# First loads in GpSimd's queue, last feed-forward weights asked for by GpSimd, gates in two parts

**Trace summary.** How to read it: one execution, slowest core, us unless ns; L and a number is a source line. 1 busy time by engine, 2 the same in 40 slices (tenths; PEclk the granted TensorE clock), 3 DMA queues, 4 the chain that set the end, 5 groups by cost and what they waited for, 6 DMA issues and landing times.

```text
span 2796.2 us, 57777 instructions; the slowest of 8 cores (2766.8 to 2796.2 us)
## 1 busy us (share of the span) xinstructions
PE 2720.9 (97%) x18052; PEld 1581.9 (57%) x18052; DVE 1524.7 (55%) x3544; ACT 1039.9 (37%) x2166; POOL 390.3 (14%) x796
## 2 busy tenths in 40 slices
PE   5999999999999999989999999999999999998999
PEld 4666666666655544434466666666666555443444
DVE  6566777666677644421124566666666775442211
ACT  5575666444455412100004554444444543120000
POOL 0011011111111000124311111001110100001432
PEclk9999999999999999999999999999999999999999
DMA  9265565564655587776633232222221257779453
GB/s 273 66 132 117 125 138 125 92 93 71 94 78 123 165 218 210 184 214 193 193 75 55 41 57 34 34 41 41 41 41 26 36 160 195 198 195 206 145 160 121
DMA packets 262610, 335.81 MB, mean 120 GB/s; under 512 B 176176, under 2 KB 176304, under 8 KB 251952
## 3 DMA queue, kind: packets, MB, share of 16 engines
q1 hardware_dynamic: 215376, 170.96, 26.0%
q0 software_dynamic: 21312, 85.53, 17.8%
q10 hardware_dynamic: 25632, 75.62, 7.5%
HBM read 284.41 MB, written 92.27 MB: 135 GB/s over the span
## 4 chain that ended last, share of the span: by engine, by line
PE 89%; DMA 4%; DVE 4%; issue 2%; SPq 1%; ACT 0%; DVEq 0%; ACTq 0%; POOL 0%; POOLq 0%
PE pp L1084 31%; PE pp L1080 15%; PE pp L1007 14%; PE pp L1025 13%; PE pz L1141 7%; PE ps L1156 7%; DMA zTt<-xm1t 2%; DMA xb4t<-x 1%; PE pp L1031 1%; PE pz L1046 1%; DMA out<-cx0t 1%; DMA cx0t<-x2d 1%; DVE x2r0t L786 0%; DMA x2d<-x2r0t 0%; DVE bs1t L741 0%
## 5 line engine op out<-in xcount | busy, mean ns | idle before, releaser
L1084 PE MATMUL pp<-xnTt,wqt 128*128 128x512 bf16 x2048 | 517.4, 379 | 0.0
L1084 PE MATMUL pp<-xnTt,wkt 128*128 128x512 bf16 x2048 | 517.1, 379 | 0.0
L1080 PE MATMUL pp<-wvt,xnTt 128*128 128x256 bf16 x4096 | 511.9, 273 | 3.4 <-DMA wvt<-wv 3.4
L1025 PE MATMUL pp<-wft,zTt 128*128 128x512 bf16 x2048 | 467.4, 382 | 29.5 <-DVE cx0t L797 25.3
L1007 PE MATMUL pp<-wot,zTt 128*128 128x512 bf16 x2048 | 458.1, 379 | 6.0 <-DVE x2r0t L786 4.6
L1080 PEld LDWEIGHTS pp<-wvt,xnTt 128*128 128x128 bf16 x4096 | 398.6, 98 | 71.2 <-issue 4.0
L1025 PEld LDWEIGHTS pp<-wft,zTt 128*128 128x128 bf16 x2048 | 200.2, 98 | 273.4 <-issue 38.7
L1007 PEld LDWEIGHTS pp<-wot,zTt 128*128 128x128 bf16 x2048 | 197.5, 98 | 232.2 <-issue 9.4
L1084 PEld LDWEIGHTS pp<-xnTt,wqt 128*128 128x128 bf16 x2048 | 198.8, 98 | 180.3
L1084 PEld LDWEIGHTS pp<-xnTt,wkt 128*128 128x128 bf16 x2048 | 198.2, 98 | 181.0
L952 DVE TENSOR_SCALAR sp0t<-ps 128x512 f32<-128x512 f32 (+3 forms) x384 | 221.0, 576 | 124.1 <-PE ps L1156 92.1
(11 more groups left out here) (220 smaller groups left out, 2947.3 us busy)
## 6 DMA issues: line engine op xcount, KB each, us to landing
wvt<-wv POOLq DMA_DIRECT2D x16, 1024.0 KB, 9.2
wqt<-wq POOLq DMA_DIRECT2D x32, 512.0 KB, 5.3
wkt<-wk POOLq DMA_DIRECT2D x32, 512.0 KB, 5.9
wot<-wobd SPq DMA_DIRECT2D x32, 512.0 KB, 7.1
x2d<-x2r0t ACTq DMA_DIRECT2D x16, 1024.0 KB, 7.1
x2d<-x2r1t ACTq DMA_DIRECT2D x16, 1024.0 KB, 6.5
xq0t<-x SPq DMA_DIRECT2D x8, 1024.0 KB, 6.4
xq1t<-x SPq DMA_DIRECT2D x8, 1024.0 KB, 6.3
```

Source lines behind the costliest of these rows:

```text
L1025: e.matmul(pp[:, :], B["zT"][:, z:z + 128], B["wf"][:, og * 8192 + dc * 512:og * 8192 + (dc + 1) * 512], start=(dc == 0), stop=False)
L1080: r = e.matmul(pp[:, 0:256], B["xnT"][:, o:o + 128], B["wv"][:, dc * 256:(dc + 1) * 256], start=(dc == 0), stop=(dc == NDC - 1))
L1084: r = e.matmul(pp[:, :], B["w" + kind][:, dc * DH:(dc + 1) * DH], tokens, start=(dc == 0), stop=(dc == NDC - 1))
```

**Starting point.**

| quantity | value |
|---|---|
| time, median of 3 runs | 2806.34 us (2799.14 to 3247.81) |
| profiled execution: its own time / span of its slowest core | 2797.73 us / 2796.2 us |
| spans of the eight cores | 2766.8 to 2796.2 us |
| TensorE matmuls busy | 2720.9 us (97%) |
| VectorE / ScalarE / GpSimd busy | 1524.7 / 1039.9 / 390.3 us |
| chain that ended last: PE / DMA / DVE | 89% / 4% / 4% |

**Task.**

```python
def layernorm(x): return (x - mean(x)) / sqrt(var(x) + 1e-5)

x = x + attn(layernorm(x))     # x: 16 sequences x 2048 tokens x 2048, f32
x = x + ffn(layernorm(x))

def attn(y):                   # 16 heads of 128, causal, with ALiBi
    q, k, v = y @ Wq.T, y @ Wk.T, y @ Wv.T
    scores = clip(q @ k.T / sqrt(128), -1024, 1024) + alibi
    return softmax(scores) @ v @ Wo.T

def ffn(y):                    # one dense product and 8 low-rank experts
    base = y @ W.T + b
    logits = y @ gate_w.T + gate_b
    w, idx = top_k(logits, 2)  # two experts per token
    g = softmax(w)
    return base + sum(g * (lora_B @ (lora_A @ y))[idx])
```

**Modification.** The tiles of x, the identity and the first weights are all asked for by GpSimd, in one queue: x0, identity, x1, x2, wv, x3 to x7, wq, x8, x9, wk, x10 to x15. The first tile is one load in place of four, and SyncE loads the constants in place of ScalarE. VectorE takes the statistics two tiles ahead in place of three for the first four tiles. The loads of the last two quarters of the feed-forward weights move from ScalarE to GpSimd, behind its sums of chunks 3 and 7. The gates' work on VectorE is cut in front of the wait for the exponential; its second part runs one chunk later.

```diff
+FIRST_WEIGHTS = {2: "wv", 7: "wq", 9: "wk"}
...
 def sync_program(e, B, D_, S):
-    for k in range(4):
-        e.dma_start(B["xb0"][:, k * 512:(k + 1) * 512],
-                    D_["x"].ap()[0][0][:, k * 512:(k + 1) * 512]).then_inc(S[f"xp{k}"], 16)
-    for i in range(1, NT):
-        if i >= XB:
-            e.wait_ge(S["ap"], i - XB + 1)
-        e.dma_start(B[f"xb{i % XB}"][:, :], D_["x"].ap()[0][i]).then_inc(S[f"xl{i % XB}"], 16)
+    e.dma_start(B["cst"][:, :], D_["cst"].ap()).then_inc(S["cst"], 16)
+    e.dma_start(B["gb"][:, :], D_["gb"].ap()).then_inc(S["cst"], 16)
...
+def load_first_weights(e, B, D_, S, names=("wv", "wq", "wk")):
+    for w in names:
         e.dma_start(B[w][:, :], D_[w].ap()[0].rearrange("p c o -> p (c o)")).then_inc(S[w], 16)
+
+def load_x(e, i, B, D_, S):
+    if i >= XB:
+        e.wait_ge(S["ap"], i - XB + 1)
+    e.dma_start(B[f"xb{i % XB}"][:, :], D_["x"].ap()[0][i]).then_inc(S[f"xl{i % XB}"], 16)
...
 def pool_program(e, B, D_, S):
-    e.dma_start(B["idb"][:, :], D_["idf"].ap()).then_inc(S["cstb"], 16)
-    for k in range(2):
-        e.memset(ones_columns(B, k), 1.0).then_inc(S["ones"], 1)
-    for k in range(4):
-        e.wait_ge(S[f"xp{k}"], 16)
-    load_first_weights(e, B, D_, S, early=True)
+    e.memset(B["gt"][:, 176:177], 0.0).then_inc(S["warm"], 1)
+
+    for i in range(NT):
+        load_x(e, i, B, D_, S)
+        if i == 0:
+            e.dma_start(B["idb"][:, :], D_["idf"].ap()).then_inc(S["cstb"], 16)
+        if i == 5:
+            for k in range(2):
+                e.memset(ones_columns(B, k), 1.0).then_inc(S["ones"], 1)
+        if i in FIRST_WEIGHTS:
+            load_first_weights(e, B, D_, S, (FIRST_WEIGHTS[i],))
...
         for c in range(NB):
             add_bias(e, s, c, B, S)
+
+            if c == 3:
+                for b in range(2):
+                    e.wait_ge(S[f"x2s{b}"], 16 * (8 * s + 8))
+                e.wait_ge(S["ap"], ln_second(s, NT - 1) + 1)
+                load_quarter(e, B["wf"], D_["wfb"], 2, S["wfl2"])
+            if c == 7:
+                for b in range(2):
+                    e.wait_ge(S[f"mt{b}"], 16 * (8 * s + 8))
+                e.wait_ge(S["pp_ev"], unit_b(s, NB - 1) + 1)
+                load_quarter(e, B["wf"], D_["wfb"], 3, S["wfl3"])
...
 def scalar_program(e, B, D_, S):
-    e.dma_start(B["cst"][:, :], D_["cst"].ap()).then_inc(S["cst"], 16)
-    e.dma_start(B["gb"][:, :], D_["gb"].ap()).then_inc(S["cst"], 16)
...
-        for b in range(2):
-            e.wait_ge(S[f"x2s{b}"], 16 * (8 * s + 8))
-        e.wait_ge(S["ap"], ln_second(s, NT - 1) + 1)
-        e.wait_ge(S["wfb"], 256)
-        load_quarter(e, B["wf"], D_["wfb"], 2, S["wfl2"])
-        for b in range(2):
-            e.wait_ge(S[f"mt{b}"], 16 * (8 * s + 8))
-        load_quarter(e, B["wf"], D_["wfb"], 3, S["wfl3"])
...
-            gates(e, s, XA_AT[u] // 4, B, S)
+            gates_top(e, s, XA_AT[u] // 4, B, S)
+    if u - 1 in XA_AT and XA_AT[u - 1] % 4 == 3:
+        gates_weigh(e, s, XA_AT[u - 1] // 4, B, S)
...
-    for i in range(3):
+    for i in range(2):
         first_stats(i)
     for i in range(NT):
+
+        if i == 4:
+            first_stats(i + 2)
...
-        if i + 3 < NT:
-            first_stats(i + 3)
+        ahead = 2 if i < 4 else 3
+        if i + ahead < NT:
+            first_stats(i + ahead)
```

More of the change, by code:

```diff
@@ L260 @@
              "mt0", "mt1", "xa_mm", "gate", "gexp", "wx", "wt_mm", "wt_cp", "cst", "cstb", "lag", "fbx0", "fbx1", "fbx2", "fbx3", "fbz", "fba",
-             "xl0", "xl1", "xl2", "xl3", "xl4", "xl5", "xp0", "xp1", "xp2", "xp3", "warm", "xc0", "xc1", "xc2", "xc3", "x2s0", "x2s1",
+             "xl0", "xl1", "xl2", "xl3", "xl4", "xl5", "warm", "xc0", "xc1", "xc2", "xc3", "x2s0", "x2s1",
              "wob", "wfb", "wv", "wq", "wk", "bt",
@@ L669, in gate_exp @@
     m = 4 * s + g
-    e.wait_ge(S["warm"], 1)
+    e.wait_ge(S["warm"], 2)
     e.wait_ge(S["gate"], GATE_N * m + GATE_EXP)
@@ L675, in scalar_program @@
 def scalar_program(e, B, D_, S):
-    e.dma_start(B["cst"][:, :], D_["cst"].ap()).then_inc(S["cst"], 16)
-    e.dma_start(B["gb"][:, :], D_["gb"].ap()).then_inc(S["cst"], 16)
+    e.wait_ge(S["warm"], 1)
+    e.activation(B["gt"][:, 177:178], B["gt"][:, 176:177], AF.Exp).then_inc(S["warm"], 1)
     e.wait_ge(S["cst"], 32)
-    e.activation(B["gt"][:, 176:177], B["cst"][:, CST_EPS:CST_EPS + 1], AF.Exp).then_inc(S["warm"], 1)
     for i in range(NT + 3):
@@ L814, in gate_logits, with gates_top @@
         x.then_inc(S["gate"], 1)
-def gates(e, s, g, B, S):
+G_GL, G_EQ, G_FIRST, G_SECOND, G_REST = 0, 32, 64, 96, 128
+G_M1, G_M2, G_LOW, G_D, G_EX, G_DEN, G_P1 = 160, 164, 168, 172, 176, 180, 184
+def gates_top(e, s, g, B, S):
     gt = B["gt"]
@@ L828, in gates @@
     iota = bass.AP(B["cst"], CST_IOTA8, [[CST_NCOL, P], [0, 4], [1, 8]])
-    gl, eq, first, second, rest = 0, 32, 64, 96, 128
-    m1, m2, low, d, ex, den, p1 = 160, 164, 168, 172, 176, 180, 184
+    gl, eq, first, second, rest = G_GL, G_EQ, G_FIRST, G_SECOND, G_REST
+    m1, m2, low, d = G_M1, G_M2, G_LOW, G_D
     def col(c):
@@ L862, in gates, with gates_weigh, mat, vec @@
     e.tensor_tensor(col(d), col(m2), col(m1), ALU.subtract).then_inc(S["gate"], 1)
+def gates_weigh(e, s, g, B, S):
+    gt = B["gt"]
+    n = GATE_N * (4 * s + g)
+    first, second, ex, den, p1 = G_FIRST, G_SECOND, G_EX, G_DEN, G_P1
+    def mat(c):
+        return bass.AP(gt, c, [[188, P], [8, 4], [1, 8]])
+    def vec(c):
+        return bass.AP(gt, c, [[188, P], [1, 4], [0, 8]])
+    def col(c):
+        return gt[:, c:c + 4]
     e.wait_ge(S["gexp"], 4 * s + g + 1)
@@ L893, in first_stats @@
     def first_stats(i):
-        if i:
-            e.wait_ge(S[f"xl{i % XB}"], 16 * (i // XB + (i % XB > 0)))
+        e.wait_ge(S[f"xl{i % XB}"], 16 * (i // XB + 1))
         for k in range(4):
-            if i == 0:
-                e.wait_ge(S[f"xp{k}"], 16)
             chunk_stats(e, ln_first(0, i), k, B[f"xb{i % XB}"][:, k * 512:(k + 1) * 512], B, S)
-    for i in range(3):
+    for i in range(2):
         first_stats(i)
     for i in range(NT):
+        if i == 4:
+            first_stats(i + 2)
         for g in range(4):
```

**Forecast.** The prediction took TensorE, busy for 97% of the span, to bound the kernel. Its terms, 24 + 5 + 8 + 2 = 39 us, were to bring the median of 2806 us to 2764, between 2744 and 2788.

**After the run.** The kernel now needs 0.77% less time.

The kernel after took 2783.36 us, median of 6 runs (2772.65 to 2891.94), beside 2802.74 us for the kernel before on the same chips. The ratio is 0.9923, with a 95% interval of 0.9902 to 0.9944: 21.6 us of 2802.7. The medians include runs in which one die was held at a lower clock; the ratios leave those out.

What follows compares the result with a forecast made beforehand.

Steps and rivals of the forecast that it cites:

- main term: Both turns to the feed-forward product: GpSimd asking for late weights frees the stores 25 us sooner, saving 24 us waiting, 5 clock.
- Core 6 as the measure of what the stall costs: Whole span: core 6, mostly escaping the stall at the turns, ends at 2766.8 us, 29.4 before core 7.
- The gates, 2 us: Gates' work on VectorE: splitting it takes a few VectorE waits away, 2 us.
- The start, 8 us: Kernel start: one queue in order of need gives first tiles and weights the whole bandwidth; early tiles about 8 us sooner.
- The rival: Second ring round: GpSimd, waiting for the last transpose, delays sums; TensorE stops 10 us more per sequence; about 2820 us, chance 0.02.

**Why the prediction was right in time and direction, and wrong in its main term.**

The forecast was 2764 us: 24 us of waiting and 5 of clock at the two turns to the feed-forward product, 8 at the start and 2 by the gates, 39 us in all (from its median of 2806 us that makes 2767, and no term stands for the last 3 us). Measured were 21.6 us less than the kernel before (ratio 0.9923), the right sign and a little over half the size. The main cause of the gain is the cut of the gates: alone it measured 0.9925 (0.9901 to 0.9948), the whole gain. The forecast had given it 2 us. The move of the weight requests, which was to bring 29 us, brought nothing by itself, so that the total came near is luck.

- **The main term, 24 us of waiting and 5 of clock by moving the weight requests off ScalarE's queue: wrong.** The step that failed was that the stores, freed, would end TensorE's stop. The trace before did show a store held for some 26 us behind eight weight requests, and TensorE waiting for that buffer. It also showed why: the last four requests were themselves waiting for the DMA transpose of the last rows, on that core issued at 2542.04 us and landed 27.4 us later, at 2569.4, and the store went out at 2571.46. What the forecast left out is the wait next in line: chunk 8 needs quarter 2 of the weights before TensorE comes to the held sum, and on that core it already waited 0.88 us for it. With the requests moved and nothing else, the first store went out 5.3 and 5.9 us into the turn in place of 24.6 and 29.3 (mean of the cores), and still the kernel took 1.0034 times as long (1.0018 to 1.005). TensorE's waits for chunk sums fell from 16.0 to 4.6 us, and those for the weights rose from 1.8 to 14.7, all of them for quarter 2. Its requests do not wait for the transpose and were made as early as before, but its last load landed 23.6 and 29.7 us after the first request in place of 14.8 and 20.0. The transpose landed later as well, 20.7 and 27.4 us after its issue in place of 16.0 and 21.4. Why quarter 2 lands later stays open: the freed stores and refills run beside it, and GpSimd asks for it in place of ScalarE; no run separates the two. A slip that changes little: the row of 16 such matmuls at the full clock shows 3.62 us, not 3.45.

- **Core 6 as the measure of what the stall costs: half right.** The forecast took the 29.4 us by which core 6, which mostly escaped the stall, ended before core 7 as the price of the stall. Core 7 itself did gain 36.4 us (2796.2 to 2759.8), near the forecast for it. But the stall strikes different cores from one execution to the next, so the gain of one core is in part chance and the time follows the worst of eight. After the change other cores still ended at 2771 to 2786 us. The forecast said that the slowest core would keep some of its stall, but its sum took nothing off for that.

- **The gates, 2 us: the term that was mis-sized.** VectorE's short chain of gate steps stopped for ScalarE's exponential and held the row and chunk sums behind it: 5.83 us from its first step to the next row sum, 3.40 with the cut. Cutting it did three things: TensorE's waits on row sums went from 4.6 to 1.3 us; the waits for the sum of the fourth chunk buffer, behind the gates of the last rows, from 4.8 to 0.2; and the waits on the first buffer from 11.2 to 6.1. The last came through the transpose: with the gates of rows 8 to 11 alone cut, it landed 8.8 and 15.7 us after its issue in place of 16.0 and 21.4, and the waits on the first buffer fell to 5.4 us; with the gates of rows 12 to 15 alone cut it did not move (16.1 and 20.5), and the fourth buffer's wait went. Together the waits fell by 9.4 on all chunk sums, 3.3 on row sums and 1.8 on weights, 14.5 of the 19.5 us that the mean core gained; the mean granted clock, 0.9968 before and 0.9983 with the cut, accounts for about 4 more (0.0015 of 2784). The residual loads stand behind the transpose of row 14 in SyncE's queue and go out 1.7 and 1.3 us sooner with the cut; that they so clear the way for the last transpose is argued from these times, as no run changed that traffic by itself.

- **The start, 8 us: half the size, and no gain in time that can be measured.** The step that failed was that one queue would bring the early tiles sooner by giving them the whole bandwidth. With the loads alone changed TensorE's wait for the first tile did not fall (15.3 us before, 16.2 after, mean of the cores), while the waits for copies did (8.4 to 1.2); all waits of the stage together went from 27.3 to 23.8 us. The DMA engines were as busy in the first 28 us as before (0.90 and 0.89), at 235 GB/s in place of 219. The first stage ended 4.5 us sooner (103.7 to 99.2), and the time of the kernel did not change measurably (1.001, 0.9976 to 1.0044). The same page of the Trainium skill that says that DMAs of all issuing engines share 16 DMA engines, "DMA: Bandwidth & Descriptors", adds that starting them from several engines saves only issue time. The trace agrees: three issuers before and GpSimd almost alone after kept them about equally busy.

- **What the change left on the table lay for the most part in late weights.** In the whole change TensorE still waited 4.1 us on the mean core for the weights, nearly all for quarter 2. Against the cut of the gates alone, the whole change traded waits for chunk sums (6.6 to 1.2 us) for these (0.0 to 4.1). With the chunks reordered so that the two late quarters are needed 8 chunks later, that wait was 0.0 and the kernel took 0.987 of the time before (0.9848 to 0.9893), some 15 us less than the change as made (0.9923 less 0.987, times 2803).

- **The rival, slower at 2820 us because GpSimd would wait for the transpose between its sums and hold up those of the second ring round:** it did not come. With the requests moved alone GpSimd did wait, 28.17 us on one core, but TensorE stopped for quarter 2 of the weights, and its waits for chunk sums fell. In the whole change the transpose landed after 14.3 and 16.8 us; that the cut of the gates is what kept the loss away there is argued, not shown.

**What to carry to other kernels.**

Where a queue is blocked, ask what its blocked entry itself waits for: moving the entry to another queue leaves that wait in place. Ask too what the bottleneck would wait for next once the queue is free: here it was another load, which then landed later. A chain of short steps that waits for another engine in its middle costs what stands behind it in order, not its own busy time; cut it at the wait. With a stall that wanders between cores, take the mean over the cores and the worst core, not the gain of one core, and prefer a change that needs the late data later to one that asks for it differently.

**What was not expected of the hardware.**

VectorE's gate steps with two inputs in SBUF stretch when they meet a sum of GpSimd. Timeline of the kernel before, core 7:

```profile
1226.37 1.26 POOL L508 TENSOR_TENSOR cx0t<-cx0t,fbxt 128x512 f32<-128x512 f32 x1
1226.56 1.12 DVE L841 TENSOR_TENSOR gttt<-gttt,csttt 128x32 f32<-128x32 f32 x1
...
1227.78 0.18 DVE L843 TENSOR_REDUCE gttt<-gttt 128x4 f32<-128x32 f32 x1
```

The step that takes 0.19 us at 1150.20 us, when GpSimd is idle, takes 1.12 here and ends 0.05 us after GpSimd's. The Trainium skill, "SBUF — State Buffer", Who interferes with whom, says that a VectorE instruction with two SBUF inputs contends with a GpSimd instruction that reads SBUF, and that the order of issue decides which of the two blocks; the trace agrees, GpSimd's sum having started first. It lengthens the gates of the last rows, which run among GpSimd's sums. The stretched steps lie in the first part of the gates, which the cut leaves where it was.

The DMA transpose of one 128x2048 bf16 tile landed between 6.6 us (gates cut alone, core 7, second sequence) and 41.7 us (weight requests moved alone, core 0, second sequence) after its issue. Within that last execution alone, with the same program on every core, it ranged from 14.4 to 41.7 us in the second sequence.
